# An LSTM over 256 steps: waits, order of matmuls, the place of c and o's tiles changed

**Trace summary.** The page is one execution under the profiler, slowest core; times in us unless marked ns, Lnnn a source line. Parts: engine busy times, 40 slices in busy tenths (PEclk is TensorE's granted clock), DMA queues, the critical chain, the costliest instruction groups (busy, mean ns, idle before and its releaser), DMA issues.

```text
span 546.2 us, 72152 instructions
## 1 busy us (share of the span) xinstructions
PE 476.9 (87%) x33419; PEld 416.6 (76%) x33419; DVE 312.9 (57%) x2239; ACT 255.2 (47%) x1600; POOL 0.7 (0%) x6
## 2 busy tenths in 40 slices
PE   8688888988888888888898888888988898889886
PEld 7577777777777777777777777777777777777775
DVE  1455556556565565656556565565556555655655
ACT  0145444444544454444544454455454544444443
POOL 0000000000000000000000000000000000000000
PEclk8779999999999999999999999999999999999999
DMA  8311111111111111111111111111111111111110
GB/s 257 105 35 34 41 39 44 44 35 39 43 44 43 29 53 34 43 40 43 44 33 53 31 44 44 41 43 34 46 41 39 43 35 48 34 43 43 38 43 22
DMA packets 44673, 25.76 MB, mean 47 GB/s; under 512 B 4972, under 2 KB 44124, under 8 KB 44636
## 3 DMA queue, kind: packets, MB, share of 16 engines
q1 hardware_dynamic: 44204, 23.85, 15.5%
q10 hardware_dynamic: 432, 1.57, 0.8%
HBM read 23.31 MB, written 2.10 MB: 47 GB/s over the span
## 4 chain that ended last, share of the span: by engine, by line
PE 56%; DVE 25%; issue 10%; ACT 7%; DMA 1%; SPq 0%; DVEq 0%
PE gates_ps L340 46%; DVE gates_ps L246 9%; DVE products L253 8%; PE proj_ps L371 7%; ACT gates L214 6%; DVE h L266 5%; DVE gates L246 2%; DMA b_in<-in_L_cond_b_dram 1%; PE turn_ps L328 1%; PE turn_ps L333 1%; DVE xproj L231 0%; ACT tanh_c L220 0%; PE gates_ps L403 0%; ACT tanh_o L217 0%; PE gates_ps L377 0%
## 5 line engine op out<-in xcount | busy, mean ns | idle before, releaser
L340 PEld LDWEIGHTS gates_ps<-h,wh 128*32 128x32 f32 x32768 | 320.9, 109 | 93.6 <-issue 79.5
L340 PE MATMUL gates_ps<-h,wh 128*32 128x32 f32 x32768 | 342.9, 199 | 50.7 <-DVE h L266 40.5
L253 DVE SCALAR_TENSOR_TENSOR products<-gates 128x16 f32<-128x16 f32 x512 | 89.2, 174 | 199.6 <-ACT gates L214 199.3
L214 ACT ACTIVATE gates<-gates_ps 128x24 f32<-128x24 f32 x512 | 97.6, 191 | 208.4 <-PE gates_ps L340 184.7
L371 PE MATMUL proj_ps<-xT,wx_piece 128*128 128x128 f32 x512 | 125.6, 328 | 10.4 <-issue 10.3
L220 ACT ACTIVATE tanh_c<-gates_ps 128x8 f32<-128x8 f32 x512 | 88.9, 175 | 23.2
L371 PEld LDWEIGHTS proj_ps<-xT,wx_piece 128*128 128x128 f32 x512 | 76.9, 189 | 26.4 <-issue 17.2
L246 DVE SCALAR_TENSOR_TENSOR gates_ps<-products 128x8 f32<-128x8 f32 x512 | 89.4, 175 | 8.8
L266 DVE SCALAR_TENSOR_TENSOR h<-tanh_o,tanh_c 128x8 f32<-128x8 f32 x512 | 85.4, 167 | 8.8 <-ACT tanh_c L220 0.7
L246 DVE SCALAR_TENSOR_TENSOR gates<-products 128x8 f32<-128x8 f32 x512 | 81.2, 159 | 0.0
L217 ACT ACTIVATE tanh_o<-gates_ps 128x16 f32<-128x16 f32 x256 | 46.9, 183 | 28.2 <-PE gates_ps L340 3.5
(11 more groups left out here) (41 smaller groups left out, 27.3 us busy)
## 6 DMA issues: line engine op xcount, KB each, us to landing
wx_piece<-in_L_cond_Wx_dram SPq DMA_DIRECT2D x256, 64.0 KB, 1.9
y<-in_x_dram SPq DMA_DIRECT2D x15, 128.0 KB
out_dram<-y SPq DMA_DIRECT2D x15, 128.0 KB
x_rows<-in_x_dram SPq DMA_DIRECT2D x14, 128.0 KB
wx<-in_L_cond_Wx_dram ACTq DMA_DIRECT2D x2, 512.0 KB, 4.6
wh<-in_L_cond_Wh_dram ACTq DMA_DIRECT2D x1, 512.0 KB, 6.7
wh<-in_L_cond_Wh_dram SPq DMA_DIRECT2D x1, 512.0 KB, 6.9
x_rows<-in_x_dram SPq DMA_DIRECT2D x3, 112.0 KB
```

The costliest lines, as they stand in the source:

```text
L214: nc.scalar.activation(gates[:, t % 2, c, 0:3 * N].rearrange("p (g n) -> p g n", n=N), preact(t, c, 3), ACT.Tanh, scale=0.25).then_inc(tan ...
L253: nc.vector.scalar_tensor_tensor(out=products[:, c, :], in0=g[:, 0:2 * N], scalar=1.0, in1=g[:, 2 * N:4 * N], op0=ALU.add, op1=ALU.mult).t ...
L340: last = nc.tensor.matmul(gates_ps[U * j:U * (j + 1), s % 2, part, W * third:W * (third + 1)], wh[:, c, col:col + U], h[:, c, :, :].rearra ...
```

**Old kernel.**

- time, median of 3 (lowest to highest): 546.03 us (545.91 to 547.79)
- the profiled execution's own time, its span: 548.15 us, 546.2 us
- mean granted TensorE clock: 0.983
- busy: PE, PEld, DVE, ACT: 476.9 (87%), 416.6 (76%), 312.9 (57%), 255.2 us (47%)
- chain that ended last, by engine: PE 56%, DVE 25%, issue 10%, ACT 7%
- L340, recurrent matmuls: 32768 records, mean 199 ns, 50.7 us idle before them, of it 40.5 for h
- L371, projection of x: 512 records, mean 328 ns

**Reference program.**

```python
xW = jnp.einsum('ntd,dk->ntk', x, Wx) + b      # x (8, 256, 256), Wx (256, 1024)
def step(carry, xw_t):
    prev_h, prev_c = carry                     # (8, 256) each
    a = xw_t + prev_h @ Wh                     # Wh (256, 1024)
    i = sigmoid(a[:, :H]); f = sigmoid(a[:, H:2*H]); o = sigmoid(a[:, 2*H:3*H]); g = tanh(a[:, 3*H:])
    next_c = f * prev_c + i * g
    next_h = o * tanh(next_c)
    return (next_h, next_c), next_h
out = x + hs                                   # hs: all next_h, h0 = cond
```

**Change tried.** Five things are done. The wait for the seeds moves from the front of a step to behind the o matmuls of the step before it, and the counts of several semaphores are scaled so that TensorE compares with its loop variable plus a constant. Half a group moves: four and a half groups instead of five stand ahead of the wait for the second half of h. The new c is written once, to SBUF (`gates`), where the tanh now reads it; before, it was written to PSUM for the tanh and a second time to SBUF for the next step. o's matmuls use tiles of 64 columns of `wh`, 8 of them instead of 16. ScalarE seeds one step past the last. Elsewhere in the diff only counts follow (`xproj_ready`, `xT_ready`, `hist_ready`).

```diff
-        def c_ps(t, c):
-            return gates_ps[:, t % 2, c, 3 * W:3 * W + N]
+        def c_of(t, c):
+            return gates[:, (t + 1) % 2, c, 3 * N:4 * N]
...
-                if t + 1 < T:
-                    seed(t + 1)
+                seed(t + 1)
...
-                    nc.scalar.activation(tanh_c[:, c, :], c_ps(t, c), ACT.Tanh, scale=0.5).then_inc(tanh_c_done[c], 1)
+                    nc.scalar.activation(tanh_c[:, c, :], c_of(t, c), ACT.Tanh, scale=0.5).then_inc(tanh_c_done[c], 1)
...
-                    add_up(c, c_ps(t, c)).then_inc(c_ready[c], 1)
-
-                def keep_c(c):
-                    add_up(c, gates[:, (t + 1) % 2, c, 3 * N:4 * N]).then_inc(c_kept, 1)
+                    nc.vector.scalar_tensor_tensor(out=c_of(t, c), in0=products[:, c, N:2 * N], scalar=0.5,
+                                                   in1=products[:, c, 0:N], op0=ALU.mult, op1=ALU.add
+                                                   ).then_inc(c_ready[c], 1)
...
                 multiply(0)
                 new_c(0)
                 multiply(1)
-                keep_c(0)
                 new_c(1)
                 hidden(0)
-                keep_c(1)
                 hidden(1)
...
-            def recur(s, c, part, q, to, third):
-                for j in range(NJ):
+            def recur(s, c, part, q, to, third, j0=0, j1=NJ):
+                for j in range(j0, j1):
                     col = HID * q + P * to + U * j
                     last = nc.tensor.matmul(gates_ps[U * j:U * (j + 1), s % 2, part, W * third:W * (third + 1)],
                                             wh[:, c, col:col + U], h[:, c, :, :].rearrange("p t n -> p (t n)"),
                                             start=False, stop=(c == NC - 1), skip_group_check=True)
                 return last
 
-            def step(k, turn, s):
-                t = BLOCK * k + BODY * turn + s
-                pe.wait_ge(gates_seeded, t + 1)
-                pe.wait_ge(h_ready[0], t + 1)
+            def step(t0, t, s):
+                pe.wait_ge(h_ready[0], t + (s + 1))
                 for q in (I, F, G):
                     recur(s, 0, 0, q, 0, AT[q])
-                for q in (I, F):
-                    recur(s, 0, 1, q, 1, AT[q])
-                pe.wait_ge(h_ready[1], t + 1)
+                recur(s, 0, 1, I, 1, AT[I])
+                recur(s, 0, 1, F, 1, AT[F], 0, NJ // 2)
+                pe.wait_ge(h_ready[1], t + (s + 1))
                 for q in (I, F, G):
                     last = recur(s, 1, 0, q, 0, AT[q])
                 last.then_inc(ifg_done[0], 1)
+                recur(s, 0, 1, F, 1, AT[F], NJ // 2, NJ)
                 recur(s, 0, 1, G, 1, AT[G])
                 for q in (I, F, G):
                     last = recur(s, 1, 1, q, 1, AT[q])
                 last.then_inc(ifg_done[1], 1)
+
                 for c in range(NC):
                     for to in range(NC):
-                        last = recur(s, c, 2, O, to, to)
+                        for j in range(NJ // 2):
+                            col = HID * O + P * to + 2 * U * j
+                            last = nc.tensor.matmul(gates_ps[2 * U * j:2 * U * (j + 1), s % 2, 2, W * to:W * (to + 1)],
+                                                    wh[:, c, col:col + 2 * U], h[:, c, :, :].rearrange("p t n -> p (t n)"),
+                                                    start=False, stop=(c == NC - 1), skip_group_check=True)
                 last.then_inc(o_done, 1)
 
                 c = s % NC
-                pe.wait_ge(piece_loaded[s], 16 * (TURNS * k + turn + 1))
+                pe.wait_ge(gates_seeded, t + (s + 2))
                 if c == 0:
-                    pe.wait_ge(xT_ready, k + 2)
-                    pe.wait_ge(xproj_ready, NM * (k + 1) + NC * turn + s // NC)
+                    pe.wait_ge(xproj_ready, t + (BLOCK + s))
+                if s == 0:
+                    pe.wait_ge(xT_ready, t0 + 2 * BLOCK)
+                pe.wait_ge(piece_loaded[s], 4 * t + 16)
...
+            pe.wait_ge(gates_seeded, 1)
+            with pe.Fori(0, T, BLOCK) as t0:
+                with pe.Fori(t0, t0 + BLOCK, BODY) as t:
                     for s in range(BODY):
-                        step(k, turn, s)
-                pe.wait_ge(hist_ready, TURNS * k + TURNS - 1)
+                        step(t0, t, s)
```

More of the change, by code:

```diff
@@ L116, in lstm_residual_kernel @@
         c_ready = [sem(f"c_ready{c}") for c in range(NC)]
-        c_kept = sem("c_kept")
         tanh_c_done = [sem(f"tanh_c_done{c}") for c in range(NC)]
@@ L189, in seed @@
                 if t < LEAD:
-                    act.wait_ge(xproj_ready, NM)
+                    act.wait_ge(xproj_ready, BLOCK)
                 elif (t - LEAD) % BLOCK == 0:
-                    act.wait_ge(xproj_ready, NM * ((t - LEAD) // BLOCK + 1))
+                    act.wait_ge(xproj_ready, BLOCK * ((t - LEAD) // BLOCK + 1))
                 at = N * ((t - 1) % BODY)
@@ L203, in keep_h @@
                 nc.scalar.copy(hist[:, :, at:at + BODY, :].rearrange("p c t n -> p c (t n)"),
-                               h[:, :, :, :].rearrange("p c t n -> p c (t n)")).then_inc(hist_ready, 1)
+                               h[:, :, :, :].rearrange("p c t n -> p c (t n)")).then_inc(hist_ready, BODY)
             seed(0)
             for t in range(T):
-                if t + 1 < T:
-                    seed(t + 1)
+                seed(t + 1)
                 if t and t % BODY == 0:
@@ L237, in copy_xT @@
                 nc.vector.tensor_copy(xT[:, :, :].rearrange("p c r -> p (c r)"), turn_ps[:, 0:NC * P]
-                                      ).then_inc(xT_ready, 1)
+                                      ).then_inc(xT_ready, BLOCK)
             def add_x(k):
@@ L243, in add_x @@
                                                in1=y[:, k, :], op0=ALU.mult, op1=ALU.add).then_inc(y_ready, 1)
-            def add_up(c, to):
-                return nc.vector.scalar_tensor_tensor(out=to, in0=products[:, c, N:2 * N], scalar=0.5,
-                                                      in1=products[:, c, 0:N], op0=ALU.mult, op1=ALU.add)
             def step(t):
@@ L299, in _ @@
                 copy_proj(m + 1, m, xproj_lead, LEAD, first_ps[m], 0)
-                copy_proj(m + 1, m, xproj[0], BLOCK, first_ps[m], LEAD).then_inc(xproj_ready, 1)
+                copy_proj(m + 1, m, xproj[0], BLOCK, first_ps[m], LEAD).then_inc(xproj_ready, NC)
             dve.wait_ge(wh_loaded, 16 * NC)
@@ L311, in _ @@
                         m = s // NC
-                        copy_proj(NM + BLOCK * k + s + 1, m, xproj[(k + 1) % 2], BLOCK, proj_ps, 0).then_inc(xproj_ready, 1)
+                        copy_proj(NM + BLOCK * k + s + 1, m, xproj[(k + 1) % 2], BLOCK, proj_ps, 0).then_inc(xproj_ready, NC)
                     if s == BLOCK - 1:
@@ L406, in _ @@
                         last.then_inc(piece_done, 1)
-            pe.wait_ge(xproj_ready, NM)
+            pe.wait_ge(xproj_ready, BLOCK)
             pe.wait_ge(x_rows_loaded, 16)
@@ L410, in _ @@
             pe.wait_ge(wh_scaled, 1)
-            with pe.Fori(0, NBLK) as k:
-                with pe.Fori(0, TURNS) as turn:
+            pe.wait_ge(gates_seeded, 1)
+            with pe.Fori(0, T, BLOCK) as t0:
+                with pe.Fori(t0, t0 + BLOCK, BODY) as t:
                     for s in range(BODY):
-                        step(k, turn, s)
-                pe.wait_ge(hist_ready, TURNS * k + TURNS - 1)
+                        step(t0, t, s)
+                pe.wait_ge(hist_ready, t0 + (BLOCK - BODY))
                 turn_h()
-                pe.wait_ge(x_rows_loaded, 16 * (k + 2))
+                pe.wait_ge(x_rows_loaded, t0 + 2 * BLOCK)
                 turn_x()
@@ L420, in _ @@
                 pe.wait_ge(h_ready[c], T + 1)
-            pe.wait_ge(xproj_ready, NM * (NBLK + 1))
+            pe.wait_ge(xproj_ready, BLOCK * (NBLK + 1))
             for c in range(NC):
```

**Forecast.** The recurrence was taken to bound the kernel: 256 steps of 1.97 us, each waiting for the last h. Net 0.05 us a step gives 13 us, plus about 2 us where TensorE sets the pace: 546 - 15 = 531 us, between 519 and 545.

**Outcome.** The edit cost 11.6% of the run time.

The changed kernel takes 609.7 us (median of 4 runs, 605.69 to 614.68) against 546.16 us: ratio 1.1161, interval 1.1074 to 1.1247. It is slower by 11.6%.

What follows compares the result with a forecast made beforehand.

Steps and rivals of the forecast that it cites:

- That the end of o decides: On ScalarE, the first tanh of c stands behind the tanh of o, which starts at 302.79 because o's matmuls come last.
- the 0.08 us that the prediction took from it: The first tanh of c, on ScalarE, was to start 0.08 us earlier in a step, at 302.79 in place of 302.87.
- That o gets 0.1 us shorter: In o's matmuls on TensorE, 16 records in place of 32 were to save between nothing and 0.16 us, taken as 0.1.
- the strongest way to the other side: 64-column records cost over twice 32-column ones: o ends 0.06 us later, tanh of c 0.03 more, 569 us; slower: chance 0.11.
- That taking the wait for the seeds from the front brings nothing: At the front of a TensorE step, the wait for seeds was long fulfilled, so moving it was counted as nothing.
- That half a group less in front of the wait for the second half of h brings nothing: On TensorE, four records fewer give the first new c 0.04 us, but the tanh of o keeps the next tanh at 302.87.
- That c in SBUF costs about 0.03 us a step: Each tanh of c on ScalarE, reading SBUF in place of PSUM, was estimated to take 0.03 us more.

**Why the prediction was wrong.**

The main cause: o's matmuls in tiles of 64 columns take 0.61 us a step in place of 0.33 us, and o's end is on the path of every step. 256 x 0.28 = 72 us; with o alone put back to 32 columns the changed kernel went from 609.7 to 538.7 us, and with o alone changed the kernel before went from about 547 to 608.6 us. That is 62 us and not 72, because steps at the turns of the loop, which TensorE itself paced, were longer before than the others (one took 309.37 - 307.33 = 2.04 us, the others 1.97) and now take 2.25 us like the rest.

**That the end of o decides: right.** The prediction said that the tanh of o stands ahead of the tanh of c on ScalarE, so that the length of o goes straight into the step. After the change the first new c waits 0.4 us for it. With o's tiles alone changed the tanh of o starts 303.32 - 301.67 = 1.65 us after the step's first matmul in place of 1.38, and the step grew by the same 0.28 us, from 1.97 to 2.25. That is shown for a longer o alone: no run made o shorter. In the kernel before, the chain runs over i, f, g and VectorE, where h starts 0.14 us after the new c of the second half (303.07 and 302.93 us), so a shorter o would soon have met that, and the 0.08 us that the prediction took from it may not have been there in full.

**That o gets 0.1 us shorter: wrong, and this is the step that failed.** It halved the number of records, and bounded the cost of one between 10 ns (as for 32 columns) and twice that. It was 38 ns, nearly four times. The bound was taken from the rate of a stream of records, which hides how much of it is overlap. A column tile is here the group of 32, 64 or 128 weight columns that a matmul uses. The runs gave the cost of a record by width and by the order in which the matmuls take the tiles, at full clock:

| columns of weights | in turn over all tiles | one tile at a time | 128 columns, in turn |
|---|---|---|---|
| 32 | 10 ns | 22 ns | 41 ns |
| 64 | 38 ns | 54 ns | 76 ns |
| 128 | - | 128 ns | 128 ns |

One tile at a time, the cost goes roughly with the width, so the total for 128 columns is 88 to 128 ns whatever the tiling. What makes 32 columns quick is the order: in turn they are cheaper by a factor of 2.2, two halves of 64 by 1.4 only. The likely reason is that neighbours on other column tiles overlap; but taking one tile at a time also puts the matmuls that add into the same PSUM columns closer together, and these runs do not separate the two. The moving operand is not the cost: with 8 columns in place of 32, a 64-column record took 60 against 62 ns, both at the granted clock of 0.50. What is left goes with the weights, most simply their load, but that is by elimination: no run here changed the load alone. The Trainium skill, in the page "TensorE: Matmul & The Clock Gate", section "LDWEIGHTS (loading the stationary operand)", puts a load at its columns divided by 1.2, in ns; an estimate from that page is 27, 53 and 107 ns for the three widths. The runs with one tile at a time agree in order and roughly in size (22, 54, 128 ns). The weight loads of the traces last longer, 109, 139 and 192 ns, and overlap; but from width to width they grow by 30 and 53 ns, close to the 27 and 53 ns by which that estimate grows. Why 64-column records gain less from the turn than 32-column ones stays open; that it is not only the number of tiles in turn is shown, since the kernel before with o's 32-column matmuls on two tiles in turn, in place of four, was no slower (549.0 against 548.7 us).

The prediction named a 64-column record of over twice the cost as the strongest way to the other side, and priced it at 0.06 us more for o; it was 0.28 us.

**That taking the wait for the seeds from the front brings nothing: wrong.** It argued that the wait was long fulfilled. Fulfilled or not, it cost: with two semaphores in front of a step's first matmul, the matmul started 0.14 us after the end of h, with one 0.04 us. That wait moved alone gave 534.5 us, ratio 0.979; with the simpler counts as well, 526.6 us, ratio 0.959. Whether the 0.10 us is the second wait itself or the working out of its count, no run separates; both went from the front together. The Trainium skill says in the page "Perfetto Trace Analysis", section "Identifying Dependency Chains", that an instruction that waits for several engines may get extra semaphore instructions ahead of it. The traces here do not show such instructions; a cost of 0.10 us a step for one wait more would fit them.

**That half a group less in front of the wait for the second half of h brings nothing: right that it gains nothing, but it has a cost.** Alone it cost 0.5% (550.2 us), in the changed kernel with o put back 1.4% (538.7 against 533.3 us, ratios 0.985 and 0.971). Behind the split a column tile comes round again after two matmuls, and the step's 128 records take 1.33 to 1.35 us in place of 1.31 to 1.32. In the fastest kernel (526.6 us) the split with the order turned, so that the tiles keep their places, took 524.8 us: there was no loss.

**That c in SBUF costs about 0.03 us a step: right.** The tanh takes 199 to 204 ns from SBUF against 175 ns from PSUM; alone it cost 1.2%, 555.3 us. How the prediction came from a copy of 64 elements to 0.03 us for 8 it does not say (it names no price for the 56 elements between), so the size was in part luck. VectorE was 21 us less busy for it (291.7 us), and no time came of that.

In the changed kernel these three nearly cancel beside the tiles of o: 0.10 us less between h and the next step's first matmul, 0.06 us more of 32-column matmuls, 0.02 us more for the tanh. So the whole change costs what the tiles of o cost alone (609.7 and 608.6 us).

**What to carry to other kernels.**

A record's share of a pipelined stream is no price for a record of another shape: where narrow tiles are cheap in turn, fewer and wider matmuls can cost more, here 0.61 us for 16 records against 0.33 us for 32, so measure one step with the new shape before counting on it. Keep a single semaphore in front of the instruction that ends the longest wait, and put waits that are long fulfilled where the engine has slack: here this alone was worth 2%, and 4% with counts that are the loop variable plus a constant. Of a change in several parts, run each alone: the one part that was worth having lay under three that cost.

**What the runs showed of the hardware that was not expected.**

In two of the kernels the granted clock stayed at its lower level although TensorE hardly paused. With o in 64 columns and moving 8 columns in place of 32, PE was busy all of the stretch from 100 to 800 us, yet the clock stayed at 0.50, 1.2 GHz (columns: stretch, us, PE busy, PEld, DVE, ACT, POOL, PEclk, DMA share, GB/s):

```profile
100.00:800.00 700.00, 700.00 (x24964) 630.19 (x24953) 256.99 (x1451) 206.01 (x1368) 0.00 (x0) 0.50 0.09 26
```

In the changed kernel, where the same matmuls move 32 columns, PE was busy for 93.34 of the 100 us from 200 to 300 us, and the clock was 1.00. With o in 128 columns the clock stayed low for more than half of the run, with PE busy for 98.94 of the 100 us from 200 to 300 us, and rose later with the same work:

```profile
PEclk9555555555555555555555558999999999999999
```

At the low clock a 32-column record in turn takes 1.46/96 = 15 ns against 1.08/96 = 11 ns at the full one (both in the changed kernel), a factor of 1.4, a 64-column record 62 against 38 ns, a factor of 1.6, and a 128-column record 1.85/8 = 231 against 128 ns, a factor of 1.8: none of them the whole factor of 2 of the clock. What made the clock stay low in these two kernels was not tried further.
